# A mixture of experts with masked segments: TensorE branches on each expert's kind and leaves out the masked columns

### What is the reference?

```python
mask = np.ones((E, L), dtype=np.float32)
mask[1, L_head:L_head + L_wrist] = 0.0
mask[2, :L_head] = 0.0
out = jnp.zeros_like(context_c)
for e in range(E):
    h = jax.nn.gelu(context_c @ ew1[e] + eb1[e], approximate=True)
    y = h @ ew2[e] + eb2[e]
    out = out + w_be[:, e][:, None, None] * mask[e][None, :, None] * y
shared = jax.nn.gelu(context_c @ sw1 + sb1, approximate=True) @ sw2 + sb2
return out + shared
...
x = x + _L0_cond_ref(x, cond_1024, ...)
x = x + _L1_cond_ref(x, cond_1024, L1_cond_weight)   # a modulated 256 x 256 product of each batch
```

### Which lines change?

Each of TensorE's expert blocks is written three times: over all columns, over the columns without the wrist, and over those without the head. TensorE loads the four picked experts' numbers into registers in step 3 and chooses the body by branches, block by block. The windows are columns 0 to 86 and 170 to 256, or 84 to 256, of each of the two rows: 344 of 512 columns. ScalarE, VectorE and the DMA queues keep their full widths. A block that spans two units asks twice. What TensorE does between blocks (`after`) now stands ahead of a block's first layer instead of between its two layers, and some entries move by one or two blocks.

```diff
+WINDOWS = {NOT_WRIST: [(0, -(-HEAD // R)), (WRIST // R, D)], NOT_HEAD: [(HEAD // R // 2 * 2, D)]}
 ...
-                     (8, 4): [(copy_rows, 0)], (9, 4): [(copy_rows, 1)], (11, 5): [(copy_rows, 2)]}
+                     (8, 5): [(copy_rows, 0)], (9, 5): [(copy_rows, 1)], (11, 5): [(copy_rows, 2)]}
 ...
-                     (2, 0): [(copy_logits, 0)], (2, 4): [(pick_top, 0)], (3, 0): [(copy_coef, 0)],
+                     (2, 1): [(copy_logits, 0)], (2, 4): [(pick_top, 0)], (3, 0): [(copy_coef, 0)],
 ...
-                     (8, 4): [(low_rows, 0)], (8, 7): [(add_rows, 0)], (9, 4): [(low_rows, 1)], (9, 7): [(add_rows, 1)],
+                     (8, 5): [(low_rows, 0)], (9, 0): [(add_rows, 0)], (9, 5): [(low_rows, 1)], (10, 0): [(add_rows, 1)],
 ...
-            after = {(2, 0): [(logits, 0)], (3, 0): [(spread_coef, 0)],
-                     (8, 4): [(turn, 0)], (8, 7): [(conv, 0)], (9, 4): [(turn, 1)], (9, 7): [(conv, 1)],
+            after = {(2, 2): [(logits, 0)], (3, 1): [(spread_coef, 0)],
+                     (8, 6): [(turn, 0)], (9, 1): [(conv, 0)], (9, 6): [(turn, 1)], (10, 1): [(conv, 1)],
                      (11, 5): [(turn, 2)], (11, 7): [(conv, 2)]}
+            EXPERT_LOADS = [(3, j) for j in (2, 3, 4, 5)]
 ...
+            def window(whole, kind):
+                if kind is None:
+                    return whole
+                (a, z), *more = WINDOWS[kind]
+                if more:
+                    return bass.AP(whole.tensor, whole.offset, [list(whole.ap[0]), [D, RH], [more[0][0], 2], [1, z]])
+                return whole.rearrange("p (r i) -> p r i", r=RH)[:, :, a:z]
 ...
-                to = hid[n % HID_RING][:]
+                to = window(hid[n % HID_RING][:], kind)
                 for c in range(DC):
+                    m_hi, m_lo = (window(x[:, grp, c], kind) for x in (x_hi, x_lo))
 ...
-                last = product(mlp[t % 2][c][:], w2_hi[:, w, j, cs], w2_lo[:, w, j, cs], h_hi[:, q], h_lo[:, q],
-                               j == 0, j == HC - 1)
+                last = product(window(mlp[t % 2][c][:], kind), w2_hi[:, w, j, cs], w2_lo[:, w, j, cs],
+                               window(h_hi[:, q], kind), window(h_lo[:, q], kind), j == 0, j == HC - 1)
 ...
+            def by_kind(load, body):
+                if not load:
+                    return body(None)
+                with pe.If(masks_some[load - 1] == 0):
+                    body(None)
+                with pe.Else():
+                    with pe.If(experts[load - 1] == NOT_WRIST):
+                        body(NOT_WRIST)
+                    with pe.Else():
+                        body(NOT_HEAD)
+                    pe.nop()
+
+            def both_layers(n, kind):
+                first(n, kind)
+                both_chunks(n - LAG, kind)
 ...
             for n in range(HC * len(STEPS)):
-                first(n)
+                if divmod(n, HC) in EXPERT_LOADS:
+                    if not experts:
+                        pe.wait_ge(top_ready, 1)
+                    b, slot = divmod(len(experts), SLOTS)
+                    e = pe.value_load(top_i[b:b + 1, slot:slot + 1], min_val=0, max_val=E - 1)
+                    experts.append(e)
+                    masks_some.append(pe.snap((e + 1) & 2))
                 for what, arg in after.get(divmod(n, HC), []):
                     what(arg)
-                if n >= LAG:
-                    for c in range(DC):
-                        second(n - LAG, c)
-            for c in range(DC):
-                for n in range(HC * len(STEPS) - LAG, HC * len(STEPS)):
-                    second(n, c)
+                if n < LAG:
+                    first(n)
+                elif load_of(n) == load_of(n - LAG):
+                    by_kind(load_of(n), lambda kind: both_layers(n, kind))
+                else:
+                    by_kind(load_of(n), lambda kind: first(n, kind))
+                    by_kind(load_of(n - LAG), lambda kind: both_chunks(n - LAG, kind))
+
+            def rest(kind):
+                for c in range(DC):
+                    for n in range(HC * len(STEPS) - LAG, HC * len(STEPS)):
+                        second(n, c, kind)
+
+            by_kind(LOADS - 1, rest)
```

More of the change, by code:

```diff
@@ L47 @@
 T_LAST = len(STEPS) - 1
+WINDOWS = {NOT_WRIST: [(0, -(-HEAD // R)), (WRIST // R, D)], NOT_HEAD: [(HEAD // R // 2 * 2, D)]}
+assert -(-HEAD // R) == D - WRIST // R
 PARTS = [(0, 0, RH, 6), (0, RH, RH, 7), (1, 0, RH, 10), (1, RH, 1, T_LAST), (1, RH + 1, 1, T_LAST)]
@@ L709, in _, with first @@
             bank_read = {2: (logits_ready, 1), 3: (coef_ready, 1), 9: (y_ready, DC), 10: (y_ready, 2 * DC)}
-            after = {(2, 0): [(logits, 0)], (3, 0): [(spread_coef, 0)],
-                     (8, 4): [(turn, 0)], (8, 7): [(conv, 0)], (9, 4): [(turn, 1)], (9, 7): [(conv, 1)],
+            after = {(2, 2): [(logits, 0)], (3, 1): [(spread_coef, 0)],
+                     (8, 6): [(turn, 0)], (9, 1): [(conv, 0)], (9, 6): [(turn, 1)], (10, 1): [(conv, 1)],
                      (11, 5): [(turn, 2)], (11, 7): [(conv, 2)]}
+            EXPERT_LOADS = [(3, j) for j in (2, 3, 4, 5)]
             pe.wait_ge(ident_ready, 1)
             warm_up(WARM_UPS)
-            def first(n):
+            def window(whole, kind):
[5 more added lines that the diff above has]
+                return whole.rearrange("p (r i) -> p r i", r=RH)[:, :, a:z]
+            def first(n, kind=None):
                 t, j = divmod(n, HC)
@@ L735, in first, with second @@
                     pe.wait_ge(gelu_ready, n - HID_RING + 1)
-                to = hid[n % HID_RING][:]
+                to = window(hid[n % HID_RING][:], kind)
                 for c in range(DC):
+                    m_hi, m_lo = (window(x[:, grp, c], kind) for x in (x_hi, x_lo))
                     if n == 0:
                         pe.wait_ge(x_hi_ready[0], c + 1)
-                    nc.tensor.matmul(to, w1_hi[:, w, j, c], x_hi[:, grp, c], start=(c == 0), stop=False)
+                    nc.tensor.matmul(to, w1_hi[:, w, j, c], m_hi, start=(c == 0), stop=False)
                     if n == 0:
                         pe.wait_ge(sw1_ready[0], 1)
-                    nc.tensor.matmul(to, w1_lo[:, w, j, c], x_hi[:, grp, c], start=False, stop=False)
+                    nc.tensor.matmul(to, w1_lo[:, w, j, c], m_hi, start=False, stop=False)
                     if n == 0:
                         pe.wait_ge(x_lo_ready[0], c + 1)
-                    last = nc.tensor.matmul(to, w1_hi[:, w, j, c], x_lo[:, grp, c], start=False, stop=(c == DC - 1))
+                    last = nc.tensor.matmul(to, w1_hi[:, w, j, c], m_lo, start=False, stop=(c == DC - 1))
                 last.then_inc(hidden_ready, 1)
-            def second(n, c):
+            def second(n, c, kind=None):
                 t, j = divmod(n, HC)
@@ L768, in second, with load_of, both_chunks @@
                     last.then_inc(step_ready, 1)
-            for n in range(HC * len(STEPS)):
-                first(n)
+            def load_of(n):
+                return UNITS[STEPS[n // HC][0]][0]
+            def by_kind(load, body):
[12 more added lines that the diff above has]
+                both_chunks(n - LAG, kind)
+            def both_chunks(n, kind):
+                for c in range(DC):
+                    second(n, c, kind)
+            experts, masks_some = [], []
+            for n in range(HC * len(STEPS)):
+                if divmod(n, HC) in EXPERT_LOADS:
[5 more added lines that the diff above has]
+                    masks_some.append(pe.snap((e + 1) & 2))
                 for what, arg in after.get(divmod(n, HC), []):
                     what(arg)
-                if n >= LAG:
-                    for c in range(DC):
-                        second(n - LAG, c)
-            for c in range(DC):
-                for n in range(HC * len(STEPS) - LAG, HC * len(STEPS)):
-                    second(n, c)
+                if n < LAG:
[6 more added lines that the diff above has]
+            def rest(kind):
+                for c in range(DC):
+                    for n in range(HC * len(STEPS) - LAG, HC * len(STEPS)):
+                        second(n, c, kind)
+            by_kind(LOADS - 1, rest)
             turn(3)
```

### What does the profiler show before the change?

How to read it: one execution, slowest core, us unless ns; L and a number is a source line. 1 busy time by engine, 2 the same in 40 slices (tenths; PEclk the granted TensorE clock), 3 DMA queues, 4 the chain that set the end, 5 groups by cost and what they waited for, 6 DMA issues and landing times.

```text
span 291.6 us, 3590 instructions
## 1 busy us (share of the span) xinstructions
PE 283.7 (97%) x1282; PEld 233.9 (80%) x1282; DVE 182.3 (63%) x373; ACT 110.8 (38%) x198; POOL 22.7 (8%) x64
## 2 busy tenths in 40 slices
PE   7999998999999999999999999999999999999985
PEld 6888886887888888888888888878878888888864
DVE  2976787352995688665685664686565445356544
ACT  4743421223474644345344223463125122223303
POOL 3400000539200000001000000000000000000000
PEclk9999999999999999999999999999999999999999
DMA  6920000007043003400012400000100100000012
GB/s 211 395 82 2 0 1 2 0 2 287 4 144 138 8 1 144 144 2 0 0 39 108 144 0 0 3 0 0 72 0 2 72 0 2 0 0 1 2 72 72
DMA packets 5201, 15.74 MB, mean 54 GB/s; under 512 B 1216, under 2 KB 1728, under 8 KB 4160
## 3 DMA queue, kind: packets, MB, share of 16 engines
q1 hardware_dynamic: 5040, 15.26, 14.4%
q10 hardware_dynamic: 144, 0.26, 0.3%
HBM read 13.42 MB, written 2.10 MB: 53 GB/s over the span
## 4 chain that ended last, share of the span: by engine, by line
PE 91%; DVE 4%; DMA 2%; ACT 1%; issue 1%; DVEq 0%
PE mlp L652 16%; PE mlp L653 15%; PE mlp L654 15%; PE hid L746 14%; PE hid L740 14%; PE hid L743 14%; DMA acc<-in_xt_dram 2%; DVE acc L573 1%; PE mlp L690 1%; ACT gelu L452 1%; DVE h_hi L627 1%; DVE run_sum L482 0%; DVE x_lo L590 0%; DVE h_lo L629 0%; PE hid L652 0%
## 5 line engine op out<-in xcount | busy, mean ns | idle before, releaser
L627 DVE CAST h_hi<-gelu 128x512 fp32r<-128x512 f32 x96 | 41.0, 427 | 90.9 <-ACT gelu L452 90.4
L452 ACT ACTIVATE gelu<-hid,b 128x512 f32<-128x512 f32 x64 | 44.1, 690 | 111.2 <-PE hid L746 111.2
L652 PE MATMUL mlp<-h_hi,w_hi 128*128 128x512 f32 x192 | 75.2, 392 | 0.0
L740 PE MATMUL hid<-x_hi,w_hi 128*128 128x512 f32 x192 | 74.9, 390 | 0.2 <-ACT x_hi L381 0.2
L743 PE MATMUL hid<-x_hi,w_lo 128*128 128x512 f32 x192 | 74.8, 390 | 0.1
L746 PE MATMUL hid<-x_lo,w_hi 128*128 128x512 f32 x192 | 74.9, 390 | 0.0
L654 PE MATMUL mlp<-h_hi,w_lo 128*128 128x512 f32 x192 | 74.8, 389 | 0.0
L653 PE MATMUL mlp<-h_lo,w_hi 128*128 128x512 f32 x192 | 74.7, 389 | 0.0
L629 DVE TENSOR_TENSOR h_lo<-gelu,h_hi 128x512 fp32r<-128x512 f32 x96 | 67.1, 699 | 3.3
L740 PEld LDWEIGHTS hid<-x_hi,w_hi 128*128 128x128 f32 x192 | 36.0, 188 | 8.0 <-ACT x_hi L381 0.3
L743 PEld LDWEIGHTS hid<-x_hi,w_lo 128*128 128x128 f32 x192 | 36.0, 188 | 7.9 <-POOL w_lo L303 0.4
(11 more groups left out here) (116 smaller groups left out, 136.0 us busy)
## 6 DMA issues: line engine op xcount, KB each, us to landing
w_raw<-in_w1e_dram SPq DMA_DIRECT2D x4, 1024.0 KB, 4.9
w_raw<-in_w2e_dram SPq DMA_DIRECT2D x4, 1024.0 KB, 4.8
acc<-in_xt_dram SPq DMA_DIRECT2D x4, 512.0 KB, 9.5
out_dram<-acc SPq DMA_DIRECT2D x6, 256.0 KB, 2.1
w_raw<-in_w1s_dram SPq DMA_DIRECT2D x3, 256.0 KB, 6.5
w_raw<-in_w2s_dram SPq DMA_DIRECT2D x1, 768.0 KB, 8.3
out_dram<-acc SPq DMA_DIRECT2D x4, 128.0 KB, 1.9
w_raw<-in_w1s_dram ACTq DMA_DIRECT2D x1, 256.0 KB, 4.8
```

The lines of the kernel that those rows point to most:

```text
L452: nc.scalar.activation(gelu[:, n % G_RING], hid[n % HID_RING][:], ACT.Gelu_apprx_tanh, bias=by).then_inc(gelu_ready, 1)
L627: v.tensor_copy(h_hi[:, n % H_RING], gelu[:, n % G_RING]).then_inc(h_hi_ready, 1)
L652: nc.tensor.matmul(to, s_hi, m_hi, start=first, stop=False)
L740: nc.tensor.matmul(to, w1_hi[:, w, j, c], x_hi[:, grp, c], start=(c == 0), stop=False)
```

### How fast was the old version?

| | |
|---|---|
| time, median of 3 runs | 293.29 us (293.05 to 293.41) |
| the profiled execution: its own time, its span | 293.4 us, 291.6 us |
| TensorE matmuls | busy 283.7 us, 97% of the span, 1282 instructions |
| TensorE weight loads (overlap the matmuls) | busy 233.9 us, 80% |
| VectorE | busy 182.3 us, 63% |
| ScalarE | busy 110.8 us, 38% |
| GpSimd | busy 22.7 us, 8% |
| chain of waits that ended last | TensorE 91%, VectorE 4%, DMA 2% |
| granted TensorE clock | full in all 40 slices |

### What happened to the run time?

New time over old: 0.949, so faster.

The changed kernel took 278.19 us (median; 278.08 to 278.53), beside 293.20 us before: a ratio of 0.949, 95% interval 0.9473 to 0.9506, so 15.0 us less. The forecast was 275 us.

What follows compares the result with a forecast made beforehand. The prediction took TensorE to set the pace, with VectorE the limit in masked blocks that split the next weights. Its sum was 293.3 - 19.2 (two masked units) + 1 (loads and branches) = 275 us, range 258 to 293 us.

Steps and rivals of the forecast that it cites:

- TensorE is the limit, and the price of a product follows its columns: Where the change acts, TensorE is busy throughout; a 344-column product takes 0.155 us, an expert unit of 16 blocks 13.8 us less.
- Two masked units of four: Among the expert units, likeliest two of four are masked, at 9.6 us a unit: 19.2 us less.
- VectorE becomes the limit where it splits the next weights: In masked blocks splitting next weights, VectorE limits near 2.1 us; average gain 0.6 us a masked block, 9.6 us a unit.
- Four register loads and the branches cost 1 us: In TensorE's expert blocks, branches run ahead of queued products; loads and branches together put 1 us on the path.
- Strongest way to the other side: In 64 expert blocks, taken branches empty TensorE's queue or await code, 0.5 us each: 32 us, 306 us; slower 0.23.

### Why the forecast held, and which of its steps failed

Main cause: TensorE set the pace, and the change gave it 192 products of 344 columns in place of 512 in the one expert unit that has a mask. With the same branches and bodies but every body over 512 columns the kernel took 291.19 us, with the short ones 278.19 us: 13.0 us of the 15.0 us. The other 1.95 us are not columns but order: with only the moved entries between blocks, and neither loads nor branches, the kernel took 291.13 us beside 293.08 us. The loads and branches, 291.19 us against 291.13 us, cost 0.06 us, within the scatter.

- **TensorE is the limit, and the price of a product follows its columns: right.** The prediction put a 344-column product at 0.155 us, between 0.117 us for 256 and 0.226 us for 512 columns. The trace after shows 0.158 to 0.160 us, so a unit (one expert for one batch, 16 blocks) gains 12.7 to 13.1 us where 13.8 us was worked out. Weight loads (0.19 us each on the profile's page) didn't hold the short products back.
- **Two masked units of four: wrong.** The trace of the kernel before has no row that tells which experts are picked, and the prediction took two as likeliest. The trace after has 192 short products, one unit. At the 9.6 us that the prediction gave a unit, this term fell from 19.2 to 9.6 us.
- **VectorE becomes the limit where it splits the next weights: wrong.** The step was 1.88 us of VectorE's work in a block plus 0.2 us of gaps, hence a pace of 2.1 us for TensorE too, and only 9.6 us gained in a unit. The 1.88 us is a mean over 50 us in which only about half of the blocks split weights; in eight that do, and that also prepare the last layer's weights, VectorE was busy 2.26 us a block, in the next eight 1.57 us. The 0.2 us of gaps comes from no run: where VectorE was pressed it was busy 98% of 16 us. With all four units short VectorE took 2.42 us a block over six blocks of that kind, slower even than forecast, and 1.93 us where it only split weights and added to `acc`. Yet TensorE kept its 0.160 us a product and 1.92 us a block without a wait. What the step left out is the overlap: TensorE needs a block's `h_lo` only three blocks later, so the burst used up lead (4.0 us down to 1.0 us) and no time, and VectorE caught up in the blocks without splits. In the changed kernel, with one short unit, at least 3.5 us of lead were left throughout that unit. That unit gave 13.0 us, and making the three others short as well gave 12.2 us each.
- **Four register loads and the branches cost 1 us: too much, though the mechanism held.** Full bodies with branches took 291.19 us and without them 291.13 us; short bodies with branches took 278.19 us and without them 278.24 us. TensorE's products go on at an even distance across blocks (20 in 3.16 us), which fits a sequencer that asks while queued products run. The Trainium skill ("Advanced Engine Details and Errata", Control Flow Timing) puts a compare-and-branch at about 108 ns; as an estimate from that figure alone, 64 blocks asked once are 6.9 us. No such sum shows in the time here. The same page of the Trainium skill (Engine Queue Depths) gives TensorE a queue of 64 entries, which is in line with that; no run here measures the depth.
- **Strongest way to the other side, each taken branch empties the queue or waits for code, for 306 us: did not happen.** Instruction transfers did rise, from 0.16 to 0.38 MB on their queue, and left no wait of TensorE. The Trainium skill ("Runtime: NRT & Kernel Launch", Instruction fetch mechanics) warns that a taken branch out of the window of fetched code stalls; the bodies jumped over here are 24 weight loads and products each, and no stall is seen, though no run shows whether a target ever lay outside that window.
- **The moved entries: left out of the sum.** They were put at nothing without a reason, though the waits of the kernel before list 0.8 us for the router's sums and 0.8 us ahead of the first two groups of transposes (a third wait there, 0.9 us at the end, stayed). Moved behind a block's second layer, and one or two blocks later, these products found their data ready: the three distances on the timeline shrank by 0.86, 0.37 and 0.72 us, 1.95 us in sum, as much as was measured.

So 275 us lay near 278.19 us by luck, because errors cancelled: one unit fewer (+9.6 us), more from the unit that there is (13.0 instead of 9.6 us, -3.4 us), no price for branches (-1.0 us) and the order (-1.95 us) make +3.25 us against +3.2 us measured (from 293.3 us and 293.2 us before, rounding apart).

### What carries over to other kernels?

Where the work depends on data, count the cases that the data really takes before putting a price on one: the price of a short product was known here to 3%, and the number of short units wasn't known at all. Before an engine's slower pace is counted as lost time, ask how long it lasts and how far ahead its results are made: a mean over a long stretch hides a burst, and here six blocks at 2.42 us against 1.92 us cost nothing, since the results were wanted three blocks later. When a diff also moves small work between large blocks, look up the waits of exactly these lines: they cost 1.95 us here, and 1.6 us of that were on the list.

### What did the runs show of the hardware?

In this program 74 run-time choices between bodies of mostly 12 products (one in each of 64 blocks, nine more where a block spans two expert units, one at the end) and four register loads cost TensorE no time that stands out from the scatter: 291.19 us against 291.13 us with full bodies, 278.19 us against 278.24 us with one unit of bodies of 1.9 us, with the program's instruction traffic more than doubled (0.16 to 0.38 MB). And a product whose columns are read out of two rows, 172 of each 256, costs almost what its columns say: 0.158 to 0.160 us at 344 against 0.117 us at 256 and 0.226 us at 512.
